# One pair of PSUM banks in turn for the epilogue products and transposes of a four-layer graph network

### What is the reference?

```python
def norm(x): return jnp.maximum(_layernorm(x), 0.0)
# L0 (product 0)
x = x + relu(adj @ (norm(x) @ W0) + b0)
# L1 (products 1, 2)
h = relu(adj @ (norm(x) @ W1) + b1)
x = x + relu(adj @ (h @ W2) + b2)
# L2 (products 3, 4)
T0 = norm(x); T1 = adj @ T0; T2 = 2.0 * (adj @ T1) - T0
x = x + T0 @ K0 + T1 @ K1 + T2 @ K2 + b3
# L3 (product 5)
x = x + (adj @ norm(x)) / adj.sum(-1, keepdims=True) @ W3
```

### What was edited?

The banks `z` and `turned` become the two halves of `z`. Every `post`, `post_kept` and `transpose` takes the half of its place in TensorE's order, in turn, and waits for the reader of the user two places back. The last `post`, which is done in two halves, uses both. The simulation that makes the orders of all engines has the same rule, so the order of work can differ from before as well.

```diff
-SHARED = {"z": {"post", "post_kept"}, "turned": {"transpose"}}
-RELEASE = {"z": {"bias", "add", "divide", "add_kept"}, "turned": {"low"}}
+TAKES = {"post": {"bias", "add", "divide"}, "post_kept": {"add_kept"}, "transpose": {"low"}}
...
-    held = {"z": None, "turned": None}
+    z_users, z_read = [], set()
...
-            if any(step in SHARED[what] and held[what] for what in held):
+            if step in TAKES and len(z_users) > 1 and z_users[-2] not in z_read:
                 continue
...
-        for what in held:
-            if step in SHARED[what]:
-                held[what] = key
-            if step in RELEASE[what] and held[what] and held[what][1:] == key[1:]:
-                held[what] = None
+        if step in TAKES:
+            z_users.append(key)
+        z_read |= {(user, *key[1:]) for user in TAKES if step in TAKES[user]}
...
-        z = psum("z", [P, ROWS])
-        turned = psum("turned", [P, ROWS])
+        z = psum("z", [P, 2, ROWS])
...
-        Z_ORDER = [(step, p, r) for _, step, p, r in ORDER["PE"] if step in ("post", "post_kept")]
-        TURNED_ORDER = [(p, r) for _, step, p, r in ORDER["PE"] if step == "transpose"]
+        Z_ORDER = [(step, p, r) for _, step, p, r in ORDER["PE"]]
+        def z_of(step, p, r):
+            return z[:, Z_ORDER.index((step, p, r)) % 2, :]
...
+        def final_z(p, r, s):
+            k = Z_ORDER.index(("post", p, r)) + ((p, r) == FINAL and s >= 2)
+            return z[:, k % 2, :]
...
-        def wait_z_free(engine, step, p, r):
+        def wait_z_free(engine, step, p, r, n=2):
             k = Z_ORDER.index((step, p, r))
-            if k == 0:
+            if k < n:
                 return
-            last, q, row = Z_ORDER[k - 1]
-            if last == "post_kept":
+            last, q, row = Z_ORDER[k - n]
+            if last == "transpose":
+                engine.wait_ge(g_ready, PLACE["DVE"]["low", q, row])
+            elif last == "post_kept":
...
             def transpose(p, r):
                 source = y[:, parity(p, r), :]
-                k = TURNED_ORDER.index((p, r))
                 wait_y(pe, p, r)
-                if k:
-                    q, row = TURNED_ORDER[k - 1]
-                    pe.wait_ge(g_ready, PLACE["DVE"]["low", q, row])
-                else:
-                    pe.wait_ge(identity_made, 1)
+                wait_z_free(pe, "transpose", p, r)
+                pe.wait_ge(identity_made, 1)
...
             def post(p, r):
                 if (p, r) != FINAL:
                     wait_y(pe, p, r)
                 wait_z_free(pe, "post", p, r)
+                if (p, r) == FINAL:
+                    wait_z_free(pe, "post", p, r, 1)
```

More of the change, by code:

```diff
@@ L438, in before @@
             return (q, row) if q != START else None
-        Z_ORDER = [(step, p, r) for _, step, p, r in ORDER["PE"] if step in ("post", "post_kept")]
-        TURNED_ORDER = [(p, r) for _, step, p, r in ORDER["PE"] if step == "transpose"]
+        Z_ORDER = [(step, p, r) for _, step, p, r in ORDER["PE"]]
+        assert set(TAKES) == {step for step, *_ in Z_ORDER} and Z_ORDER[-1] == ("post", *FINAL)
+        def z_of(step, p, r):
+            return z[:, Z_ORDER.index((step, p, r)) % 2, :]
         T_ORDER = [(step, p, r) for _, step, p, r in ORDER["DVE"] if step in ("bias", "add_kept")]
@@ L585, in high @@
                     act.wait_ge(transposed, PLACE["PE"]["transpose", p, r])
-                    step = nc.scalar.activation(out, turned[:], ACT.Copy)
+                    step = nc.scalar.activation(out, z_of("transpose", p, r), ACT.Copy)
                 else:
@@ L632, in bias @@
                 wait_t_free(dve, "bias", p, r)
-                nc.vector.tensor_tensor(subs(t_of("bias", p, r)), subs(z[:]),
+                nc.vector.tensor_tensor(subs(t_of("bias", p, r)), subs(z_of("post", p, r)),
                                         b[:, p:p + 1, :].to_broadcast([P, KT, P]),
@@ L647, in add @@
                     dve.wait_ge(kept_added, PLACE["DVE"]["add_kept", 2, r])
-                nc.vector.tensor_tensor(columns(x, r), z[:], columns(x, r), ALU.add).then_inc(added, 1)
+                nc.vector.tensor_tensor(columns(x, r), z_of("post", p, r), columns(x, r), ALU.add).then_inc(added, 1)
             def stats_of(p, r):
@@ L714, in low @@
                 if p == 3:
-                    step = nc.vector.tensor_tensor(out, (spread if (p, r) in SPREAD else turned)[:], half, ALU.subtract)
+                    step = nc.vector.tensor_tensor(out, spread[:] if (p, r) in SPREAD else z_of("transpose", p, r), half,
+                                                   ALU.subtract)
                 else:
@@ L723, in add_kept @@
                 wait_t_free(dve, "add_kept", p, r)
-                nc.vector.tensor_tensor(subs(t_of("add_kept", p, r)), subs(z[:]),
+                nc.vector.tensor_tensor(subs(t_of("add_kept", p, r)), subs(z_of("post_kept", p, r)),
                                         b[:, 3:4, :].to_broadcast([P, KT, P]),
@@ L748, in divide @@
                     step = nc.vector.scalar_tensor_tensor(
-                        subs(columns(x, r))[:, s, :],
-                        subs((z if (p, r) != FINAL or s < 2 else turned)[:])[:, s, :],
+                        subs(columns(x, r))[:, s, :], subs(final_z(p, r, s))[:, s, :],
                         inverse[:, r * KT + s:r * KT + s + 1], subs(columns(x, r))[:, s, :],
@@ L776, in transpose @@
                 source = y[:, parity(p, r), :]
-                k = TURNED_ORDER.index((p, r))
                 wait_y(pe, p, r)
-                if k:
-                    q, row = TURNED_ORDER[k - 1]
-                    pe.wait_ge(g_ready, PLACE["DVE"]["low", q, row])
-                else:
-                    pe.wait_ge(identity_made, 1)
+                wait_z_free(pe, "transpose", p, r)
+                pe.wait_ge(identity_made, 1)
                 for s in range(KT):
-                    step = nc.tensor.transpose(subs(turned[:])[:, s, :], subs(source)[:, s, :], identity[:])
+                    step = nc.tensor.transpose(subs(z_of("transpose", p, r))[:, s, :], subs(source)[:, s, :],
+                                               identity[:])
                 step.then_inc(transposed, 1)
@@ L796, in post @@
                         pe.wait_ge(half_added, s // 2 + 1)
-                    out = (z if (p, r) != FINAL or s < 2 else turned)[:, s * P:(s + 1) * P]
-                    step = nc.tensor.matmul(out, subs(y[:, parity(p, r), :])[:, s, :], POST[p],
+                    step = nc.tensor.matmul(subs(final_z(p, r, s))[:, s, :], subs(y[:, parity(p, r), :])[:, s, :], POST[p],
                                             start=True, stop=True)
@@ L808, in post_kept @@
                 for s in range(KT):
-                    step = nc.tensor.matmul(subs(z[:])[:, s, :], subs(kept[:])[:, s, :], K0_LESS_K2,
+                    step = nc.tensor.matmul(subs(z_of("post_kept", p, r))[:, s, :], subs(kept[:])[:, s, :], K0_LESS_K2,
                                             start=True, stop=True)
```

### What did one profiled run look like?

One profiled execution on the slowest core, in us unless ns is written; L12 is line 12 of the kernel. 1 busy time (PEld: TensorE's weight loads), 2 busy tenths in 40 slices (PEclk: granted clock), 3 DMA queues, 4 the chain that ended last, 5 costly groups with the idle time before them and its releaser, 6 DMA issues.

```text
span 1123.7 us, 12766 instructions
## 1 busy us (share of the span) xinstructions
PE 1104.3 (98%) x5080; PEld 917.2 (82%) x5080; DVE 789.8 (70%) x1033; ACT 675.9 (60%) x670; POOL 0.7 (0%) x6
## 2 busy tenths in 40 slices
PE   5999999999999999999999999999999999999998
PEld 4778888888888888888888878888888888888887
DVE  7998766565565543799986698775557666549986
ACT  7885765666566665666666557664344443437663
POOL 0000000000000000000000000000000000000000
PEclk9999999999999999999999999999999999999999
DMA  9999798897798888878888896886555665547996
GB/s 373 389 365 357 281 342 317 316 322 289 286 343 321 327 305 331 316 263 300 307 311 323 296 332 246 321 332 231 203 193 213 230 208 205 206 169 311 348 353 223
DMA packets 56363, 328.71 MB, mean 293 GB/s; under 512 B 6256, under 2 KB 6512, under 8 KB 25072
## 3 DMA queue, kind: packets, MB, share of 16 engines
q1 hardware_dynamic: 56304, 327.90, 79.4%
HBM read 325.78 MB, written 2.10 MB: 292 GB/s over the span
## 4 chain that ended last, share of the span: by engine, by line
PE 80%; DVE 12%; DMA 4%; ACT 3%; issue 2%; SPq 0%; DVEq 0%; ACTq 0%
PE acc L855 25%; PE acc L851 25%; PE acc L852 25%; DVE a_low L616 6%; PE z L798 4%; DVE kept L707 2%; ACT a_high L537 2%; DMA adj_row<-adj_rows 2%; DMA raw<-adj_blocks 1%; ACT u L572 1%; DVE g_low L718 1%; DVE stats L658 1%; DVE u L681 0%; DVE y L627 0%; DVE t L724 0%
## 5 line engine op out<-in xcount | busy, mean ns | idle before, releaser
L616 DVE TENSOR_TENSOR a_low<-raw,a_high 128x2048 fp32r<-128x2048 f32 x244 | 557.2, 2289 | 245.5 <-ACT a_high L537 244.5
L537 ACT ACTIVATE a_high<-raw 128x2048 fp32r<-128x2048 f32 x244 | 466.4, 1914 | 297.8 <-PE acc L855 273.3
L851 PE MATMUL acc<-a_high,g_high 128*128 128x512 f32 x1532 | 602.4, 393 | 12.3 <-DVE g_low L718 12.3
L855 PE MATMUL acc<-a_low,g_high 128*128 128x512 f32 x1532 | 598.2, 390 | 1.6 <-DVE a_low L616 1.6
L852 PE MATMUL acc<-a_high,g_low 128*128 128x512 f32 x1532 | 597.3, 390 | 0.0
L851 PEld LDWEIGHTS acc<-a_high,g_high 128*128 128x128 f32 x1532 | 288.5, 188 | 69.8 <-DVE g_low L718 12.3
L855 PEld LDWEIGHTS acc<-a_low,g_high 128*128 128x128 f32 x1532 | 288.1, 188 | 65.3 <-DVE a_low L616 5.3
L852 PEld LDWEIGHTS acc<-a_high,g_low 128*128 128x128 f32 x1532 | 288.4, 188 | 58.1
L544 ACT ACTIVATE adj_row<-adj_row 128x1024 f32<-128x1024 f32 x128 | 134.4, 1050 | 49.7 <-DMA adj_row<-adj_rows 48.9
L798 PEld LDWEIGHTS z<-w,y 128*128 128x128 f32 x380 | 49.0, 191 | 8.5 <-issue 2.9
L798 PE MATMUL z<-w,y 128*128 128x128 f32 x380 | 50.7, 276 | 2.4 <-DVE t L724 1.2
(11 more groups left out here) (45 smaller groups left out, 159.1 us busy)
## 6 DMA issues: line engine op xcount, KB each, us to landing
raw<-adj_blocks SPq DMA_DIRECT2D x244, 1024.0 KB, 6.4
adj_row<-adj_rows SPq DMA_DIRECT2D x128, 512.0 KB, 6.7
x<-x_t SPq DMA_DIRECT2D x8, 256.0 KB, 6.9
out_t<-x SPq DMA_DIRECT2D x7, 256.0 KB, 6.6
w<-weights SPq DMA_DIRECT2D x1, 448.0 KB, 7.2
b<-biases SPq DMA_DIRECT2D x1, 256.0 KB, 8.5
out_t<-x SPq DMA_DIRECT2D x2, 128.0 KB, 1.7
```

The source lines that it names most:

```text
L537: nc.scalar.activation(a_high[:, l % SPLIT_SLOTS, :], raw[:, l % RAW_SLOTS, :], ACT.Copy).then_inc(high_split, 1)
L616: nc.vector.tensor_tensor(a_low[:, l % SPLIT_SLOTS, :], raw[:, l % RAW_SLOTS, :], a_high[:, l % SPLIT_SLOTS, :].bitcast(F32), ALU.subtract ...
L851: nc.tensor.matmul(out, g_high[p % 2][:, g_at], high, start=first and k == 0, stop=False)
L855: step = nc.tensor.matmul(out, g_high[p % 2][:, g_at], low, start=False, stop=last and k == KT - 1)
```

### What were the times without the change?

| | us |
|---|---|
| median of 3 runs | 1128.39 (1127.14 to 1130.73) |
| the profiled execution, its own time | 1125.5 |
| span in the profile | 1123.7 |
| TensorE matmuls busy | 1104.3 (98% of the span) |
| VectorE busy | 789.8 (70%) |
| ScalarE busy | 675.9 (60%) |
| DMA, mean rate | 293 GB/s |

### Did it help?

The kernel needs nearly the same time, 0.17% less.

| | before | after |
|---|---|---|
| median of 19 runs | 1128.31 us (1125.83 to 1130.73) | 1125.88 us (1124.58 to 1127.49) |
| ratio | | 0.9983, 95% interval 0.9976 to 0.9990 |
| profiled execution, its own time / span | 1125.5 / 1123.7 us | 1127.2 / 1125.4 us |

What follows compares the result with a forecast made beforehand. TensorE was taken to bound the kernel. From 1128.4 us, 2.5 us of waits came off, giving 1125.9 us, and 0.6 us were taken back: 1126.5 us, range 1123.5 to 1130.5 us, with 0.71 for within 0.3%.

Steps and rivals of the forecast that it cites:

- TensorE bounds the kernel: Whole kernel: TensorE is busy for 1104.3 of 1123.7 us and hardly ever stands still where the small products run.
- The removed wait: Small products waiting for the reader of the one just before: 1.2 + 1.1 + 0.2 = 2.5 us in all, to go.
- The read ended long before: With the bank of two rounds ago, VectorE's read would have ended long before the small product needs that bank.
- waits of the rebuilt order: An estimated 0.6 us given back, for instance for products waiting for the low part, 1.6 us in all before.
- Sharing the pair with the three transposes: Transposes share the two banks and hold theirs through a ScalarE and a VectorE step, but are only three.
- busiest from 480 to 640 us: VectorE 85% busy there; in its busiest stage with small products TensorE is busy 158.78 of 160.00 us.
- The rival: Earlier small products and readers delay VectorE's splits; eight row blocks wait 0.7 us each, 5.6 us added, 1133 us; slower: 0.15.

### Why was the prediction right: the waits for the bank's reader went, by sums whose parts were off?

The main cause of the measured outcome is this: on a kernel in which TensorE is busy for 98% of the span, a small product had to stand until VectorE had read the result of the small product before it, and the second bank takes that away. Giving the small products the two banks in turn, with every engine's order of work left as it was, gave 0.9979 of the time (0.9969 to 0.9988), as much as the whole change, 0.9983 (0.9976 to 0.9990). Moving three products to their new, earlier places on the old banks gave 1.0055 (1.0041 to 1.0069), so the changed order brings nothing by itself. The predicted 1126.5 us were measured as 1125.9 us, a change within 0.3%, as forecast; it is clear of noise all the same, at 1.9 us.

- TensorE bounds the kernel, and what can be gained are its waits for a bank. This held. Its busy time did not change, and the time from the first small product to the last fell from 1029.9 to 1028.2 us.
- The removed wait, put at 2.5 us. Too small: this took the idle time of the profile, in which the modelled ends of overlapping matmuls hide a part of each wait. By the starts, TensorE lost 3.4 us at six small products that began 0.15 us after a reader ended, where the prediction knew of four. At the largest, the 1.08 us of idle time were 1.24 us of lost time.
- "The read ended long before." True of all but one. After the change the kept product of row block 7 still stands until 0.15 us after an `add` on VectorE ended, which is the reader two places back; it costs 1.0 us. The rebuilt order had put that product two tiles of 0.68 us earlier. With that product and the `post` ahead of it put back to their old places this wait was not in the trace (the time, 0.9980 of before, could not tell it from the whole change).
- Another part of the 3.4 us had a second limit right behind it. The `post` of product 2, row block 5, lost 1.09 us before and 0.61 us after, since the making of its input `y` on VectorE ends when it always did, 475.6 us behind the first small product. The prediction did not look at what each wait would turn into.
- 0.6 us were taken back for waits of the rebuilt order, expected at the low parts of blocks. What was given back was 1.0 + 0.6 = 1.6 us, and at small products. So 3.4 - 1.6 = 1.8 us stands against the predicted 2.5 - 0.6 = 1.9 us: two terms missed, in opposite ways, by about one microsecond each, and that the sum came out is luck. It is no full account either: short waits for inputs, about 0.2 us each, were two before and are three after, and the products inside the small groups lie 0.25 us closer in all, so the measured 1.7 us is met by small parts that cancel.
- Sharing the pair with the three transposes, which hold a bank through ScalarE and VectorE, cost nothing: no wait for one of their readers appears in the trace after.
- VectorE was said to be busiest from 480 to 640 us, at 85%, with TensorE busy for 158.78 of 160 us. Of the stages with small products it is busier from 640 to 700 us, 52.95 of 60 us or 88%, and there TensorE is busy for 58.74 us. That is where the largest wait lay. The sum did not use it.
- The rival, small products and readers that come earlier and make TensorE wait, had a true core, one wait of 1.0 us, but only three of 59 steps moved. On the old banks the same moves did cost 6.2 us. Its price was added up wrongly: 5.6 us on top of 1128.4 are 1134.0 us, and on top of 1126.5 are 1132.1 us, not 1133.

That a bank of its own lets VectorE read while TensorE writes another result is as the page "PSUM — Partial Sum Buffer" of the Trainium skill has it in its section "Summary: rules for kernel authors", which asks for a different bank there and for semaphores by bank. The trace agrees: with the pair and the old order, eight small products started at 671.08 us and the matmul behind them at 671.89 us, and VectorE began to read the other bank between the two, at 671.49 us, and took its usual 0.69 us.

What stays open: how much of the gain the other waits take in the long run. In the single traces, the idle times behind the first small product that have nothing to do with a bank add up to 0 us before, 0.4 us after the change, 1.8 us with the pair and the old order of work, and 1.1 us with the pair and only the shift of the `post` of product 2, row block 2 (idle times over 0.15 us each). One of these, 1.0 us with the old order, is TensorE meeting a split that a late load held up on ScalarE; the rest may be chance of one execution. All three kernels with the pair took 1028.1 to 1028.2 us from the first small product to the last, though their waits stand at different places; whether that is chance or a limit that they share is not shown.

### What carries over to other kernels?

When a bank is released by a reader on another engine, price the wait by the starts of the matmuls around it, and then ask for each wait what ends just before the reader does: the next limit may leave half of it. A second bank in turn is worth what TensorE stands for the reader, here 0.2% of a kernel with 59 such uses, since most already had time to spare: before the change, 43 of the 57 small products and transposes that share a bank with an earlier one started 10 us or more behind its last reader. If a built-in simulation lays out the program, list the steps that it moved, since a looser rule also moves work toward the new limit.

### What did the runs show of the hardware that was not expected?

- In the kernel with the old banks and three small products at earlier places, TensorE stood for 3.13 us in the midst of a busy stretch, and some 1.4 us after it had resumed the granted clock went down to 1.2 GHz, for 3.4 us, which cost 1.6 us more than the wait itself. Two of the six executions of that kernel have a mean clock of 1.000. In the profiled one a wait of 2.29 us, which ended at 500.44 us, did not bring it down: the granted clock was 1.00 in the windows from 500.4 to 510 us.
- From the end of a VectorE read to the start of the small product that waited for it there were 0.15 us, at each of the twelve waits for a bank in the traces: six before the change, one after it, five with the old banks and the earlier places.
